# Small attentions of a four-layer kernel: scores in groups of two instead of four, other copy shares, all counters started at one

## The chip, the cores and the metric

The kernel runs on one core of one Trainium2 chip. Its time is the device time of one launch in microseconds; the number for a kernel is the median over its runs. All data are fp32. Five engines work side by side and wait for one another by semaphores: PE (TensorE, matmuls and transposes into the 8 banks of PSUM), DVE (VectorE), ACT (ScalarE), POOL (GpSimd) and SP (which issues the DMAs).

## The reference, cut to what matters

Four layers follow each other on x of 4 batches x 256 rows x 256 columns. Cross inputs come from a context of the same shape.

```
L0:  x = attn(q from ctx, k/v from ctx and x: 512 keys, 16 heads of 16; mask ADDED); rms; mlp (gelu, 1024)
L1:  twice: x += attn(layernorm(x), ctx; 16 heads of 128, one learned key); then mlp
L2:  x += attn(ln(x), ln(x); 16 heads of 16; scores * mask - 10000 * (1 - mask))      "2"
     x += attn(ln(x), ctx;   16 heads of 16; scores * mask - 10000 * (1 - mask))      "2c"
     x += mlp(ln(x))
L3:  x = layernorm(x + attn(x, ctx; 32 query heads of 8, 8 key heads; mask ADDED))
attn: softmax(q k^T / sqrt(d)) v, then an output projection
```

## The kernel before, in words

Everything is written out by hand for each engine: one function per engine lists its instructions in order, and each instruction waits for counts of semaphores that a class `Tally` computes for its stage. The stages run in this order: attention "0", mlp 0, two wide attentions, mlp 1, attention "2" (its eight parts are the four batches of self attention and the four of cross attention), mlp 2, attention "3" with the last norm.

The three small attentions share one plan, the class `Small`. A part (one batch) of stage "0" has 32 units, of stage "2" 16 units and of stage "3" 32. A unit is one head (in stage "0" half its queries) with 128 x 512 scores, which fill one bank. Each engine loops over slots; slot s is where unit s enters:

- PE at slot s: at the first slot of a quad of four units, the scores of all four (`scores`, L518). Head j of the quad has its 16 (or 8) columns in rows 32j to 32j+31 of the array, so each of these matmuls uses 32 rows, and four of them stand next to each other in the four row strips. Banks 0 to 3 hold one unit each. Then, lagging, come the transposes of the exponentials of unit s-4 or s-5 into banks 4 and 5, the product with v of a quad (`times_v`, bank 6), and one of the other jobs of the part: projections of q, k, v for the next part, transposes of reciprocals, the output projection y, and the transposes of the normed rows (`turn_rows`, L464). Those other jobs all use bank 7, one after the other, and each waits until the one before it has been taken out.
- DVE at slot s: `maxima(s)` adds the additive mask, scales and finds the negated maximum (one 512 wide instruction in stage "0", two of 256 in the others). In stage "2" (`kinds="mult"`) a 512 wide multiplication by the mask, `times_mask` (L1103), stands before it; it also carries the scores out of PSUM, so PE may overwrite the bank as soon as it is done. After the maxima of the last unit of a quad DVE does all four multiplications of the next quad in a row. DVE further does `queries` (L1067) and `values` (L1085), the reciprocals (`invert`), `outputs` (two instructions), `add_outputs` with row statistics, `norm_rows`, and, in stages "0" and "3", some of the copies of the transposes to SBUF.
- ACT at slot s: the copy of the transposes of unit s-3 or s-4 (L896) unless DVE has it, the exponentials of unit s, the keys (`keys`), and the rows turned (L856).
- POOL does masks, powers and biases; SP issues the loads in an order written out by hand.

The places of the other jobs are set by a few numbers: `projected` gives the slot at which PE projects q, k, v; `after` the slot at which DVE takes a result out; `invert_slot` that of the reciprocals. `vector_copies` is a tuple of residues: of units mod 8 it names those whose transposes DVE copies (two of eight in stage "0", three of eight in stage "3", none in stage "2").

Semaphores start at 0. For nine of them (`STARTED`) the program adds 1 at the start, so that waits for "the one before the first" are satisfied; SP does this behind its first fourteen loads (L386).

## Time and profile before

| what | value |
|---|---|
| median of 3 runs | 1600.87 us (1599.76, 1600.87, 1607.07) |
| the profiled execution | 1607.07 us, of which the span is 1605.0 us |
| PE busy | 1493.2 us, 93% of the span |
| DVE busy | 949.4 us, 59% |
| ACT busy | 908.1 us, 57% |
| attention "0" | about 18 to 196 us of the span |
| attention "2" (all eight parts) | about 1076 to 1346 us, its units 1081 to 1330 |
| attention "3" | about 1393 to 1605 us |

In the page's 40 slices of about 40 us each, PE shows 9 (90% or more) from the second to the 27th and 7 or 8 in most of the last thirteen; DVE shows 9 in four slices of attention "2" and 4 or 5 in the wide attentions. A busy PE is not a PE at its peak. What was idle, and for whom it waited, stands in the rows further below.

### The profile page before, as it was taken

How to read it: one execution, taken by the hardware profiler on the slowest of the kernel's cores; microseconds unless marked ns; L12 is line 12 of the kernel's file. 1: busy time of each engine (PE TensorE's matmuls, PEld its weight loads, DVE VectorE, ACT ScalarE, POOL GpSimd, SP SyncE). 2: the span in 40 equal slices, each digit the busy share in tenths (PEclk: the TensorE clock that was granted, in tenths of full speed). 3: DMA queues.
4: the chain of work that ended last, by engine and by line, in shares of the span. 5: the costliest groups of instructions: out<-in, count | busy, mean ns of one | idle time of the engine just before them, and what ended most of it. 6: DMA issues, size and time to landing. Idle time of an engine off the chain costs nothing.

```text
span 1605.0 us, 28634 instructions
## 1 busy us (share of the span) xinstructions
PE 1493.2 (93%) x9824; PEld 1146.4 (71%) x9824; DVE 949.4 (59%) x3398; ACT 908.1 (57%) x2803; POOL 85.3 (5%) x89
## 2 busy tenths in 40 slices
PE   7999999999999999999999999997888879888886
PEld 5666687788787777778787878775656557755554
DVE  4777624545454455544455455238999991278885
ACT  5788824444444344444344444327888884388896
POOL 2000010000000001000000000110010010100000
PEclk9999999999999999999999999998999999999998
DMA  7000103010100101001010000010001000000000
GB/s 283 2 2 2 62 1 118 1 47 15 47 15 1 61 1 60 1 1 60 1 61 1 1 0 1 1 53 1 2 1 41 8 8 7 0 2 8 21 2 14
DMA packets 10878, 40.64 MB, mean 25 GB/s; under 512 B 2416, under 2 KB 2672, under 8 KB 8688
## 3 DMA queue, kind: packets, MB, share of 16 engines
q1 hardware_dynamic: 10736, 38.82, 6.8%
q8 instruction: 80, 1.31, 0.3%
q14 instruction: 62, 0.51, 0.1%
HBM read 37.77 MB, written 1.05 MB: 24 GB/s over the span
## 4 chain that ended last, share of the span: by engine, by line
PE 68%; DVE 11%; ACT 6%; issue 5%; DVEq 0%; POOLq 0%; POOL 0%; ACTq 0%
PE bank L726 7%; PE bank L707 7%; PE bank L740 7%; PE bank L699 7%; PE bank L686 7%; PE bank L689 7%; PE bank L666 5%; PE bank L655 5%; PE bank L715 4%; PE bank L545 3%; DVE probs L1121 3%; ACT probs L888 3%; DVE probs L1103 3%; PE bank L532 3%; DVE q_res L1067 2%
## 5 line engine op out<-in xcount | busy, mean ns | idle before, releaser
L888 ACT ACTIVATE probs<-probs,negmax 128x256 f32<-128x256 f32 (+1 forms) x640 | 346.9, 549 | 78.3 <-DVE negmax L1121 77.9
L959 ACT ACTIVATE pT<-bank 128x512 f32<-128x512 f32 x128 | 76.5, 597 | 387.8 <-PE bank L715 387.8
L545 PEld LDWEIGHTS bank<-ident,probs 128*128 128x128 f32 x1536 | 175.5, 145 | 110.6 <-issue 55.1
L545 PE MATMUL bank<-ident,probs 128*128 128x128 f32 x1536 | 232.4, 287 | 23.1 <-DVE pT L1129 12.5
L1236 DVE TENSOR_REDUCE stats<-bank 128x1 f32<-128x257 f32 x256 | 108.4, 425 | 212.4 <-PE bank L707 211.4
L1121 DVE CUSTOM_DVE_ANT_0 probs<-bank,mask_a 128x256 f32<-128x256 f32 (+1 forms) x384 | 176.2, 508 | 37.6 <-PE bank L532 33.4
L896 ACT ACTIVATE pT<-bank 128x512 f32<-128x512 f32 x304 | 178.1, 587 | 33.1 <-PE bank L545 32.9
L726 PE MATMUL bank<-pT,probs 128*128 128x256 f32 x512 | 132.6, 381 | 2.7 <-ACT pT L959 2.7
L707 PE MATMUL bank<-kT,pT 128*128 128x257 f32 x512 | 132.7, 382 | 0.6 <-ACT pT L942 0.6
L532 PE MATMUL bank<-kT,q_res 32*128 32x256 f32 (+1 forms) x1280 | 114.8, 465 | 17.0 <-DVE negmax L1121 13.8
L888 ACT ACTIVATION_READ_ACCUMULATOR probs<-probs,negmax 128x1 f32 x640 | 126.1, 197 | 0.0
L950 ACT ACTIVATE probs<-bank,stats 128x257 f32<-128x257 f32 x256 | 118.7, 474 | 3.5 <-DVE stats L1239 3.5
L726 PEld LDWEIGHTS bank<-pT,probs 128*128 128x128 f32 x512 | 95.8, 190 | 19.5 <-ACT pT L959 3.7
L707 PEld LDWEIGHTS bank<-kT,pT 128*128 128x128 f32 x512 | 96.3, 190 | 17.9 <-issue 3.2
L921 ACT ACTIVATE pT<-bank,cols 128x256 f32<-128x256 f32 x96 | 45.1, 474 | 107.7 <-PE bank L655 107.6
L1121 DVE CUSTOM_DVE_ANT_0 probs<-probs,mask_a 128x256 f32<-128x256 f32 x256 | 102.4, 451 | 0.0
L655 PE MATMUL bank<-hT,w_m 128*128 128x256 f32 x384 | 96.4, 382 | 1.3 <-DVE negmax L1121 1.3
L666 PE MATMUL bank<-w_m,pT 128*128 128x256 f32 x384 | 95.2, 379 | 0.3 <-ACT pT L921 0.3
L532 PEld LDWEIGHTS bank<-kT,q_res 32*128 32x128 f32 x1280 | 58.8, 192 | 45.4 <-issue 22.0
L1354 POOL TENSOR_TENSOR rstd<-ms,half 128x2 f32<-128x2 f32 x32 | 23.3, 729 | 1221.7 <-DVE ms L1022 1107.7
L1103 DVE TENSOR_TENSOR probs<-bank,mask_m 128x512 f32<-128x512 f32 x128 | 79.3, 681 | 9.8 <-PE bank L532 9.8
L1250 DVE TENSOR_SCALAR probs<-probs,stats 128x257 f32<-128x257 f32 x256 | 79.0, 351 | 4.5
(107 smaller groups left out, 2445.1 us busy)
## 6 DMA issues: line engine op xcount, KB each, us to landing
w_m<-in_w SPq DMA_DIRECT2D x6, 1024.0 KB, 7.1
g_qkv<-in_g SPq DMA_DIRECT2D x4, 1536.0 KB, 7.3
q_res<-in_g SPq DMA_DIRECT2D x4, 1536.0 KB, 6.3
w_qkv<-in_w SPq DMA_DIRECT2D x3, 768.0 KB, 4.3
g_bv<-in_gbv SPq DMA_DIRECT2D x8, 256.0 KB, 6.7
g_o<-in_go SPq DMA_DIRECT2D x4, 512.0 KB, 3.4
q_res<-in_go SPq DMA_DIRECT2D x4, 512.0 KB, 3.4
rows<-in_rows SPq DMA_DIRECT2D x1, 1664.0 KB, 14.0
```

What stands on the lines that cost most here:

```text
L532: last = mm(out, q_res[at, p % 2, i * c.res + r, q * P:(q + 1) * P], kT[at, p % 2, i % c.ktiles, 0:c.kv * P], start=True, stop=True)
L545: last = nc.tensor.transpose(out[:, n * P:(n + 1) * P], probs[:, u % PROBS, q * T + t * P:q * T + (t + 1) * P], ident[:, :])
L655: last = mm(bank[f % 4][:, 0:T], w_m1[:, k, f * P:(f + 1) * P], hT[:, b, k, :], start=(k == 0), stop=(k == KT - 1))
L666: last = mm(bank[4 + q][:, 0:D], h1T[:, f - 2, q * P:(q + 1) * P], w_m2[:, f - 2, :], start=(f == 2), stop=(f == FT + 1))
L686: mm(out[:, 0:T], g_qkv[g % 2][:, 1, k, h * P:(h + 1) * P], ctxT[:, b, k, :], start=(k == 0), stop=(k == KT - 1))
L707: mm(bank[q][:, 0:K1], qT1[:, n % 2, q * P:(q + 1) * P], kT1[:, n % 2, :], start=True, stop=True).then_inc(sem("b_scores"), 1)
L726: last = mm(bank[PV_BANK][:, 0:T], v1[:, u % 2, t, h * P:(h + 1) * P], pT1[:, n % 2, t, :], start=(t == 0), stop=(t == QT - 1))
L888: last = nc.scalar.activation(s, s, ACT.Exp, bias=negmax[:, u % PROBS, k:k + 1], scale=-1.0, accum_out=sums[:, tile % 2, q, j * c.res + r: ...
L896: nc.scalar.activation(pT[:, u % TURNED, :], bank[4 + u % 2][:, :], ACT.Copy).then_inc(sem("a_tout"), 1)
L950: last = nc.scalar.activation(probs1[:, n % 2, q, :], bank[q][:, 0:K1], ACT.Exp, bias=stats1[:, n % 2, 1, q:q + 1], scale=scale, accum_out ...
L1103: v.tensor_tensor(probs[:, u % PROBS, :], bank[u % QUAD][:, :], mask_m[:, mask_side(p), :], ALU.mult).then_inc(sem("a_masked"), 1)
L1121: last = v.tensor_tensor_reduce(out[:, at], src[:, at], mask_a[:, mask_side(p), at], -c.scale, HIGHEST, ALU.add, ALU.min, negmax[:, u % PR ...
```

## The change

The change touches the small attentions and the start. In stage "2" (`group=2`) PE writes the scores of two units instead of four at a time, and DVE multiplies by the mask one unit ahead of the maxima instead of four at once. `after` is now the last slot of a group for every stage. In stage "2" that moves DVE's other jobs one or two slots later, the reciprocals two slots later, ACT's keys two slots later, and PE's projections from slots 3, 6, 13 of a part to 2, 6, 14. In stages "0" and "3" the group stays four; only `norm_rows` moves, two slots later. DVE copies none of the transposes of stage "0" (before: 32 of 128) and 32 of 128 in stage "3" (before: 48). All 62 semaphores with a base now start at 1, and SP adds these 62 in front of its first load.

```diff
@@ Tally
-        self.base, self.per = {n: base.get(n, int(n in STARTED)) for n in per}, per
+        self.base, self.per = {n: base.get(n, 1) for n in per}, per
@@ Small
     def after(self, slot):
-        return slot - 1 if self.kinds == "mult" else slot | (QUAD - 1)
-
-    def invert_slot(self, tile):
-
-        return (tile + 1) * self.units // 2 + (1 if self.kinds == "mult" else 3)
+        return slot | (self.group - 1)
...
-        at = [3, 6, 13] if self.kinds == "mult" else [2, 6, 14] if len(self.loads()) == 3 else [2, 6, 14, 22, 26]
+        at = [2, 6, 14] if len(self.loads()) == 3 else [2, 6, 14, 22, 26]
...
     def by_vector(self, u):
-        return u % 8 in self.vector_copies
+        return u % QUAD in self.vector_copies
...
-    Small("0", [...], kv=4, kinds="add", scale=1.0 / 16, vector_copies=(0, 4)),
+    Small("0", [...], kv=4, kinds="add", scale=1.0 / 16),
...
-          scale=0.25, turn_lag=5, copy_lag=3, host="l21"),
+          scale=0.25, group=2, turn_lag=5, copy_lag=3, host="l21"),
...
-          scale=8.0 ** -0.5, vector_copies=(0, 3, 6), host="l3t"),
+          scale=8.0 ** -0.5, vector_copies=(0,), host="l3t"),
@@ SP, ahead of its first load
+            for name in sorted(base):
+                sp.sem_inc(sem(name), 1)
@@ PE, scores
                     if first >= QUAD:
-                        pe.wait_ge(sem(free), st.at(free, 0, first))
+                        pe.wait_ge(sem(free), st.at(free, 0, first + c.group - QUAD))
                     for part in range(QT // c.halves):
-                        for u in range(first, first + QUAD):
+                        for u in range(first, first + c.group):
...
-                    if s < c.count and s % QUAD == 0:
+                    if s < c.count and s % c.group == 0:
@@ ACT, attention
-                    for what, p in c.projected(ahead) if ahead >= 0 else []:
-                        if what[0] == "k":
-                            keys(what, p)
+                    if slot >= 1:
+                        for what, p in c.projected(slot - 1):
+                            if what[0] == "k":
+                                keys(what, p)
@@ DVE, attention
                 if c.kinds == "mult":
-                    for u in range(QUAD):
-                        times_mask(u)
+                    times_mask(0)
                 for slot in range(c.last_slot() + 1):
                     if slot < c.count:
+                        if c.kinds == "mult" and slot + 1 < c.count:
+                            times_mask(slot + 1)
                         maxima(slot)
-                        if c.kinds == "mult" and slot % QUAD == 3 and slot + 1 < c.count:
-                            for u in range(slot + 1, slot + 1 + QUAD):
-                                times_mask(u)
...
-                        if c.after(c.y_slot(p) + 1) + 2 == slot:
+                        if c.y_slot(p) + 5 == slot:
                             norm_rows(x.norm, x.b, dst)
```

PE in the middle of attention "2", at the first slots of a part, before. `bank<-kT,q_res` are scores, `ident,y_rows` the turning of normed rows, `ident,probs` transposes of the exponentials, `pT,v_two` the product with v, `hT,w_qkv` the projection of q:

```order
L532 MATMUL bank<-kT,q_res 128x256 x8
L464 MATMUL bank<-ident,y_rows 128x128 x4
L545 MATMUL bank<-ident,probs 128x128 x8
L567 MATMUL bank<-pT,v_two 32x256 x8
L545 MATMUL bank<-ident,probs 128x128 x8
L502 MATMUL bank<-hT,w_qkv 128x256 x2
L532 MATMUL bank<-kT,q_res 128x256 x8
```

The same stretch on PE with the change (all lines stand four or so lower in the file):

```order
L528 MATMUL bank<-kT,q_res 128x256 x4
L460 MATMUL bank<-ident,y_rows 128x128 x4
L541 MATMUL bank<-ident,probs 128x128 x8
L528 MATMUL bank<-kT,q_res 128x256 x4
L563 MATMUL bank<-pT,v_two 32x256 x8
L541 MATMUL bank<-ident,probs 128x128 x4
L498 MATMUL bank<-hT,w_qkv 128x256 x2
L541 MATMUL bank<-ident,probs 128x128 x4
L498 MATMUL bank<-hT,w_qkv 128x256 x2
L528 MATMUL bank<-kT,q_res 128x256 x4
```

The same eight score matmuls per four units now stand in two batches of four, with transposes on both sides of each batch, and both halves of q's projection stand ahead of the next quad's first scores.

DVE at the end of a part of attention "2", before. `probs<-bank,mask_m` is the multiplication by the mask, ISA the maxima (two and their read-outs for a unit), `recipT` and `oT` the outputs, `v_two` the values in bank 7 for which PE's turning of rows waits:

```order
L1121 ISA negmax 128x1
L1146 COPY recipT<-bank 128x256
L1150 TENSOR_TENSOR oT<-bank,recipT 128x256
L1085 TENSOR_TENSOR v_two<-bank,rows 128x8x16 x4
L1121 ISA probs,negmax<-probs,mask_a 128x256
L1121 ISA negmax 128x1
```

And with the change:

```order
L1100 TENSOR_TENSOR probs<-bank,mask_m 128x512
L1118 ISA probs,negmax<-probs,mask_a 128x256
L1118 ISA negmax 128x1
L1118 ISA probs,negmax<-probs,mask_a 128x256
L1118 ISA negmax 128x1
L1143 COPY recipT<-bank 128x256
L1147 TENSOR_TENSOR oT<-bank,recipT 128x256
L1038 TENSOR_SCALAR y_rows<-x_rows,mv,rstd 128x256 x2
L1082 TENSOR_TENSOR v_two<-bank,rows 128x8x16 x4
```

The values are taken out at slot 15 of a part instead of slot 13, behind the multiplication of the next part's first unit, and `norm_rows` (`y_rows<-x_rows`) has come to stand directly ahead of them.

## Rows read from the trace of the kernel before

**Rows 1.** Busy time by stretch, attentions "0", "2", "3": stretch, length, engines, clock.

```profile
18.00:196.00 178.00, 168.56 (x1929) 118.23 (x1929) 131.47 (x399) 144.77 (x356) 10.56 (x10) 0.99 0.11 43
1081.00:1330.00 249.00, 204.23 (x1786) 143.88 (x1782) 230.12 (x830) 203.76 (x667) 18.08 (x18) 0.93 0.04 11
1399.00:1590.00 191.00, 161.22 (x1595) 108.75 (x1588) 153.77 (x674) 165.37 (x589) 4.59 (x6) 0.95 0.03 8
```

**Rows 2.** Stretches of attention "2" between starts of PE's row turning (PE, PEld, DVE, ACT, POOL).

```profile
1081.00:1141.42 60.42, 46.87 (x402) 32.77 (x398) 52.85 (x192) 45.99 (x153) 2.40 (x3) 0.92 0.00 1
1141.42:1172.54 31.12, 26.59 (x233) 18.78 (x233) 29.52 (x107) 25.78 (x84) 2.18 (x2) 0.94 0.01 2
...
1266.23:1296.78 30.55, 25.12 (x232) 17.77 (x233) 29.78 (x107) 25.79 (x84) 3.06 (x3) 1.00 0.04 10
1296.78:1322.61 25.83, 20.31 (x192) 13.92 (x193) 24.31 (x93) 22.98 (x76) 0.87 (x2) 0.93 0.05 12
1141.42:1296.78 155.36, 130.94 (x1160) 93.12 (x1161) 148.60 (x531) 128.96 (x420) 13.49 (x13) 0.96 0.04 13
```

**Rows 3.** PE's waits in attention "2", 1081 to 1345 us: total, times, longest.

```profile
PE bank L464 <- DVE v_two L1085: 18.6, 6, 3.2
PE bank L502 <- ACT hT L856: 8.5, 5, 4.8
```

**Rows 4.** PE in order of time in attention "2": start, length, [idle before].

```profile
1156.04 1.15 PE L532 MATMUL bank<-kT,q_res 32*128 32x256 f32 x16
1157.12 1.09 PE L545 MATMUL bank<-ident,probs 128*128 128x128 f32 x8
1158.46 1.07 PE L567 MATMUL bank<-pT,v_two 128*32 128x256 f32 x16 [0.25 <-ACT pT L896]
```

**Rows 5.** Score matmuls of six quads, 1137 to 1181 us: ns min/median/max.

```profile
L532 PE MATMUL bank<-kT,q_res x96: 374/374/478, 1137.2 to 1180.4; 32*128 32x256 f32 x96
```

**Rows 6.** DVE in order of time around PE's longest wait.

```profile
1168.35 0.73 DVE L1041 TENSOR_SCALAR y_rows<-x_rows,mv,rstd 128x256 f32<-128x256 f32 x2
1169.00 0.42 DVE L1121 CUSTOM_DVE_ANT_0 probs<-probs,mask_a 128x256 f32<-128x256 f32 x1
...
1169.34 1.48 DVE L1121 CUSTOM_DVE_ANT_0 probs<-probs,mask_a 128x256 f32<-128x256 f32 x1
...
1170.75 0.41 DVE L1146 COPY recipT<-bank 128x256 f32<-128x256 f32 x1
...
1171.61 0.87 DVE L1085 TENSOR_TENSOR v_two<-bank,rows 128x128 f32<-128x128 f32 x4
```

**Rows 7.** POOL in order of time, the same moment.

```profile
1169.16 1.37 POOL L1349 TENSOR_TENSOR x_rows<-x_rows,rows 128x512 f32<-128x512 f32 x1 [3.61 <-DVE y_rows L1041]
```

**Rows 8.** Two multiplications by the mask, in order of time on DVE.

```profile
1150.54 1.27 DVE L1103 TENSOR_TENSOR probs<-bank,mask_m 128x512 f32<-128x512 f32 x2
1151.73 1.89 DVE L1067 TENSOR_SCALAR q_res<-bank,cols,marks 128x256 f32<-128x256 f32 x4
```

**Rows 9.** SP's issues at the start, in order of time.

```profile
7.09 0.66 SPq L370 DMA_DIRECT2D rows<-in_rows  x1
8.36 0.82 SPq L370 DMA_DIRECT2D w_m<-in_w  x2
```

**Rows 10.** PE's first instruction, in order of time.

```profile
6.52 2.08 PE L502 MATMUL bank<-hT,w_qkv 128*128 128x256 f32 x4 [6.52 <-DMA marks<-in_marks]
```

**Rows 11.** PE's waits in attention "0", 18 to 196 us.

```profile
PE bank L545 <- DVE pT L1129: 4.0, 6, 0.9
PE bank L532 <- DVE negmax L1121: 2.7, 6, 0.9
```

**Rows 12.** PE's waits in attention "3", 1399 to 1590 us.

```profile
PE bank L532 <- DVE negmax L1121: 11.1, 15, 2.1
PE bank L545 <- DVE pT L1129: 8.5, 6, 2.1
```

**Rows 13.** The profile page, ACT's copies of the transposes: busy us, mean ns.

```profile
L896 ACT ACTIVATE pT<-bank 128x512 f32<-128x512 f32 x304 | 178.1, 587 | 33.1 <-PE bank L545 32.9
```

More of the change, by code:

```diff
@@ L129, in after @@
     def after(self, slot):
-        return slot - 1 if self.kinds == "mult" else slot | (QUAD - 1)
-    def invert_slot(self, tile):
-        return (tile + 1) * self.units // 2 + (1 if self.kinds == "mult" else 3)
+        return slot | (self.group - 1)
     def last_slot(self):
-        return self.norm_slot(len(self.parts) - 1) | (QUAD - 1)
+        return self.after(self.norm_slot(len(self.parts) - 1))
     def loads(self):
@@ L197 @@
 SMALL = [
-    Small("0", [Part("0", b, "v0", "o0", 0, False, None, "l0") for b in range(B)], kv=4, kinds="add", scale=1.0 / 16,
-          vector_copies=(0, 4)),
+    Small("0", [Part("0", b, "v0", "o0", 0, False, None, "l0") for b in range(B)], kv=4, kinds="add", scale=1.0 / 16),
     Small("2", [Part("2", b, "v2", "o2s", 1, True, "l21", "l22") for b in range(B)]
           + [Part("2c", b, "v2c", "o2c", 0, False, "l22", "l23") for b in range(B)],
-          scale=0.25, turn_lag=5, copy_lag=3, host="l21"),
+          scale=0.25, group=2, turn_lag=5, copy_lag=3, host="l21"),
     Small("3", [Part("3", b, "v3", "o3", 1, False, "l3t", "l3") for b in range(B)], res=4, kinds="add",
-          scale=8.0 ** -0.5, vector_copies=(0, 3, 6), host="l3t"),
+          scale=8.0 ** -0.5, vector_copies=(0,), host="l3t"),
 ]
@@ L311, in stage @@
             for n, v in per.items():
-                base[n] = base.get(n, int(n in STARTED)) + turns * v
+                base[n] = base.get(n, 1) + turns * v
             return t
@@ L352, in build @@
             S[name] = norm_stage(name)
+        base["r_add"] = 1 + len(ADDED)
         def end(st, name, turns=1):
@@ L385, in _ @@
             load(rows[:, 2:, :].rearrange("p r d -> p (r d)"), a["rows"][:, 2 * D:].to_broadcast([P, (len(ROWS) - 2) * D]), "s_rows")
-            for name in STARTED:
-                sp.sem_inc(sem(name), 1)
             def mlp_weights(n):
@@ L1183, in attention @@
                     for tile in range(c.tiles):
-                        if c.invert_slot(tile) == slot:
+                        if (tile + 1) * c.units // 2 + 3 == slot:
                             invert(tile)
```

8 lines of the change are left out of this document (4 added, 4 removed).

## The prediction

> **What bounds the kernel now.** I read the busy time by stretch first, then the waits inside the stretches, and last the order of time around the longest one. The change leaves the mlps and the wide attentions as they are, so only three stretches matter [rows 1]. In attention "0" (178 us) PE is busy for 168.6 us and DVE for 131.5: PE bounds it. In attention "2" (249 us) it is the other way round: DVE 230.1, PE 204.2, ACT 203.8. In attention "3" (191 us) no engine is full: PE 161.2, DVE 153.8, ACT 165.4.
>
> Attention "2" is where the groups change. Its full parts show as five periods between two starts of PE's row turning: 155.36 us in all, 31.07 each, of which DVE is busy 29.72, PE 26.19 and ACT 25.8 [rows 2]. The reader is to see that PE has 4.9 us to spare per period and DVE 1.35. Of PE's 4.9 us, 3.1 are one wait: before the rows are turned, PE waits for DVE to take the values out of bank 7, six times, 18.6 us [rows 3]. PE can't do anything else then, since its instructions stand in one row.
>
> **Part by part: the scores of attention "2".** A score matmul uses 32 rows of the array, and the four heads of a quad run beside each other: the 16 records of a quad (each fp32 matmul gives two) last mostly 374 ns, which would be about 6 us end to end, and the whole quad is over in 1.15 us. The next instruction starts 1.08 us after the first [rows 4, 5]. So a quad is four waves of four: two halves of the queries times two records. A group of two has the same four waves, with two matmuls in each, since both halves of one head use the same row strip. It should take the same 1.08 us for half the work. A part has 8 groups instead of 4 quads, so PE gets 4 x 1.08 = 4.3 us more per part. The lower bound for a group is 0.54 us (if the two halves of a head could overlap, or a quad's cost were by matmul), which makes nothing more; the upper is 1.15. I take 1.08.
>
> Here a rule speaks against me. The Trainium skill, page "TensorEngine Tiling (Array Packing)", section "Performance Considerations" under "PSUM Bottleneck", says that tiling makes TensorE faster but not the emptying of PSUM, which may then be the bound. By that rule slower scores would hide behind DVE, and the sum below would lose its attention "2" term; the rows of this stage do show DVE fuller than PE. The question is whether PE's spare time suffices.
>
> **The wait for the values.** With the change this wait starts at the end of the scores of units 16 and 17 (counted from the part's first unit 0), because DVE does at slot 15: one multiplication by the mask (0.60 us, half of 1.19 between two starts [rows 8]), two maxima (0.34 each, so 0.7), the two outputs (0.86 from their start to that of the values), `norm_rows` (0.65) and the values (0.87, some 0.8 without the overlap) [rows 6]. That is 3.6 us, of which PE waits all if PE is the later engine. Before, the stretch from the end of norm_rows to the end of the values cost 3.1 us of PE's time, and 1.06 us of that was a maximum of 1.48 instead of 0.42 us, while POOL added its bias at 1169.16 to 1170.53 [rows 6, 7]. The maxima of this stage read two tiles of SBUF, the values one of PSUM. In the new order the values stand there, so I expect this 1.06 us back on DVE; it does not shorten the 3.6, which is counted without it.
>
> **The sum per period.** PE's work 26.19 + 4.3, plus 3.6 for the values, plus about 0.4 for the wait on ACT's hT (8.5 us over five times before, of which 4.8 once [rows 3]; the rest are up to 1.2, and PE now has one more group of scores ahead of it): 34.5 us. DVE's work of 29.7 us is shorter, so PE with that wait becomes the bound: +3.4 us for each of the five periods, 17 us. The first two parts (60.42 us) have PE busy for 46.87; with eight more groups (8.6) and its 4.8 us wait for ACT it is at 60.3, so I add 2 us for the waits that don't fit. The last part (25.83 us, PE 20.31, no projections for a next one) comes to 20.3 + 4.3 + about 3 = 27.6, +2. Attention "2" together: +21 us. Finer masks, keys two slots later and projections at 2, 6, 14 I cost at nothing: DVE still does each instruction once, and PE reaches bank 7 behind the transposes of two units, scores, the product with v and the transposes of a third, 1.09 + 1.08 + 1.07 + about 0.5 = 3.7 us [rows 4], while DVE needs 0.6 + 0.7 + 1.8 for mask, maxima and queries, and the reciprocals [rows 6, 8]. If that cover fails, 0.5 us per part and job, 12 us in all, are added.
>
> **The clock.** The last of the five periods is granted the full clock, with PE busy for 25.12 us; in the first it is 0.94, and PE busy for 26.59 [rows 2]. After more and longer waits the lower of the two levels (1.2 GHz) may come in every period, 1.5 us each. I add 1 us, and 8 at the upper end.
>
> **The start.** SP now adds 62 counts before its first load. Nine of them stand today between the issue that ends at 7.75 and the next at 8.36 us, so one costs at most 0.61 / 9 = 0.068 us [rows 9]; with a little of that for the pause between any two issues I take 0.061, and 3.8 us for 62. PE's first matmul waits for loads of that queue [rows 10] and nothing covers them, so all 3.8 are on the path; the nine removed further down hid behind loads still in flight and give nothing back. Bounds: 3.4 to 4.2.
>
> The Trainium skill, page "Advanced Engine Details and Errata", section "DMA Bandwidth Details", gives a semaphore increment of about one cycle on this chip. By that the 62 would cost nothing and the sum would be 4 lower; the row has the instruction on SP at 0.06 us.
>
> **Copies and norm_rows in attentions "0" and "3".** ACT takes 32 copies more in "0" and 16 in "3", at 0.587 us each [rows 13], about 0.5 beside the next instruction: 16 and 8 us. ACT is busy 144.8 of 178 and 165.4 of 191 us [rows 1], so there is room on average, but in quads without projections ACT will be late. For "3" I count two thirds of the 8 us, +5; for "0", where PE with 168.6 us stays above ACT's 144.8 + 16, only the first and last part, which have fewer projections, +3. Against it stand PE's waits for DVE: 4.0 + 2.7 us in "0" and 11.1 + 8.5 in "3" [rows 11, 12]. Copies by DVE are behind most of the 12.5 us, and `norm_rows` ahead of a quad's last maxima behind some of the 11.1. DVE loses 32 and 16 copies (512 wide, as the multiplications of 0.6 us [rows 8]), and `norm_rows` goes behind the last maxima, ahead of nothing that PE waits for in "3". I expect 3 us back in "0" and 5 in "3", so zero together, with -16 (most of the 26.3 us gone, 10 paid on ACT) and +12 (nothing back, 60% of 23 paid) as ends.
>
> **The sum.** 21 + 1 + 3.8 + 0 = 26 us on the profiled execution's 1607.07 us, 1633. That execution is 6.2 us above the median of the runs shown; the rest of the runs are at 1600.9 and 1599.8. Against the median I forecast 1600.9 + 26 = 1627 us, 1.6% slower.
>
> **Rivals.**
>
> PE's spare time suffices. For it: PE's 26.19 + 4.3 = 30.5 is below 31.07, and the present wait of 3.1 us might shrink to the rest as DVE gets 1.06 us back. Against it: the wait follows from the order on DVE, not from PE's idleness. It decides if the wait falls under 0.6 us. Then attention "2" stays and only the start counts: 1605 us, within what can be told from no change.
>
> Faster, by a DVE that has been emptied. For it: the 26.3 us of PE's waits for DVE in "0" and "3", and 1.06 us of DVE time per part in "2", about 7. Against it: what leaves DVE there, ACT must do. It decides if a group of two costs PE under 0.8 us, so that attention "2" is bound by DVE still and gains up to 7, while "0" and "3" give 16. Then 1600.9 + 3.8 - 7 - 16 = 1582 us.
>
> PE and DVE take turns in attention "2". Each group of scores waits for DVE or lets it wait, because only two units are ahead where four were. For it: DVE's queries (1.8 us) and values now stand behind a mask that itself waits for scores. Against it: a bank is freed three units ahead. With 0.5 us for each third group (6 x 8 x 0.5 = 24 us less what is counted, about +16) and the lower clock in every period (+7) it is 1627 + 23 = 1650 us.
>
> **How the numbers follow.** Forecast 60%, turns 25%, PE's spare time 9%, faster 6%. The range reaches down to 1608, where half of the attention "2" term is gone with 9 us less in "0" and "3", and up to 1652, where the turns are in full. A measurement of this kernel can tell 0.5%, 8 us, from no change. Slower by more than that: the forecast and the turns but for their low tail, 0.85; within it 0.09; faster 0.06.
>
> **What would show it.** The first matmul near 10.3 us instead of 6.5 shows the start. In attention "2" periods of 34 to 35 us, with score groups of about 1.1 us, PE busy near 30.5 and a wait for the values of 3.5 us or more, and DVE down from 96% to 86%, show the main term. Groups of 0.6 us, or periods at 31 us, would make it wrong. In "0" and "3" the copies by DVE should be gone or fewer, PE's waits for them too, and the stretches should keep their length within 5 us; a "3" shorter by 10 would show that I sized DVE's part too low.

## The result, and the profile after

| kernel | median us | runs | against before, same chip | 95% interval |
|---|---|---|---|---|
| the change | 1649.95 | 4 (1646.79 to 1652.70) | 1.0305 | 1.028 to 1.0331 |

The change makes the kernel 3.05% slower, 49 us, on a kernel before that measured 1600.62 us beside it. The forecast was 1627 us with a range of 1608 to 1652: the sign and the range held, but 23 of the 49 us were not in the sum, and the number is the one that the "take turns" rival gave. The profiled execution took 1648.13 us, of which the span is 1645.7.

The page of the changed kernel, sections 1, 2 and two groups of section 5:

```profile
PE 1533.1 (93%) x9824; PEld 1169.4 (71%) x9824; DVE 913.1 (55%) x3350; ACT 928.9 (56%) x2851; POOL 83.5 (5%) x89
...
PE   7999999999999999999999999988888888978886
...
PEclk9999999999999999999999999999898899999999
...
L892 ACT ACTIVATE pT<-bank 128x512 f32<-128x512 f32 x352 | 210.1, 598 | 82.5 <-PE bank L541 81.6
...
L1100 DVE TENSOR_TENSOR probs<-bank,mask_m 128x512 f32<-128x512 f32 x128 | 88.1, 689 | 54.7 <-PE bank L528 52.3
```

PE is 40 us busier than the 1493.2 of before and still at 93%, although it issues the same matmuls. ACT has its 48 copies more (352 against the 304 of [rows 13]). DVE's masks now wait 52.3 us for scores of PE. The three slices with a clock of 8 (from 1152, 1234 and 1275 us) lie in attention "2".

Stretches of attention "2" between starts of the row turning, the answer to [rows 2] (start:end, length, then busy us and count of PE, PEld, DVE, ACT, POOL, granted clock, DMA share, GB/s):

```profile
1145.71:1184.47 38.76, 33.51 (x233) 23.25 (x233) 28.49 (x107) 26.25 (x84) 1.97 (x3) 0.85 0.00 1
...
1145.71:1335.46 189.75, 163.51 (x1161) 114.15 (x1161) 143.62 (x531) 131.20 (x420) 12.15 (x14) 0.87 0.04 12
1335.46:1366.45 30.99, 24.52 (x200) 17.07 (x201) 25.25 (x97) 24.88 (x82) 1.25 (x3) 0.89 0.02 4
```

A period is 37.95 us (189.75 / 5) where it was 31.07. PE is busy for 32.70 of it and idle for 5.25, DVE is busy for 28.72 and idle for 9.2: neither is full. The granted clock is 0.87 where it was 0.96.

PE's waits in those five periods, with the one that ends where the first period starts, the answer to [rows 3] (for whom: total us, times, longest):

```profile
PE bank L460 <- DVE v_two L1082: 27.3, 6, 4.6
PE bank L563 <- DVE oT L1147: 2.6, 5, 0.5
PE bank L581 <- ACT kT L871: 0.9, 5, 0.2
```

PE and then DVE in order of time around one of these waits (start, length, what; the bracket is the idle time before it):

```profile
1216.94 1.13 PE L528 MATMUL bank<-kT,q_res 32*128 32x256 f32 x8
...
1222.63 1.11 PE L460 MATMUL bank<-ident,y_rows 128*128 128x128 f32 x4 [4.56 <-DVE v_two L1082]
```

```profile
1217.61 0.69 DVE L1100 TENSOR_TENSOR probs<-bank,mask_m 128x512 f32<-128x512 f32 x1
...
1218.89 0.69 DVE L1100 TENSOR_TENSOR probs<-bank,mask_m 128x512 f32<-128x512 f32 x1
...
1220.18 0.43 DVE L1143 COPY recipT<-bank 128x256 f32<-128x256 f32 x1
...
1220.71 0.42 DVE L1147 TENSOR_TENSOR oT<-bank,recipT 128x256 f32<-128x256 f32 x1
1221.05 0.73 DVE L1038 TENSOR_SCALAR y_rows<-x_rows,mv,rstd 128x256 f32<-128x256 f32 x2
1221.69 0.88 DVE L1082 TENSOR_TENSOR v_two<-bank,rows 128x128 f32<-128x128 f32 x4
```

These eight lines show PE's wait. PE ends the scores of units 16 and 17 at 1218.07. The mask of unit 16, which needs them, starts at 1218.89, since DVE is still at the maxima of unit 14. From there to the next part's rows PE waits for DVE's whole chain: mask, two maxima, outputs, `norm_rows`, values. From 1218.89 to the end of the values at 1222.57 are 3.7 us, and 0.8 us come from DVE being late. The row turning after the wait takes 1.11 us.

The other half of the loop stands behind the wait. One period earlier PE comes out of it at 1184.47, and its second group of scores takes 2.08 us instead of 1.13. DVE has run out of scores meanwhile. First PE, then DVE:

```profile
1187.22 2.08 PE L528 MATMUL bank<-kT,q_res 32*128 32x256 f32 x8
```

```profile
1189.33 0.69 DVE L1100 TENSOR_TENSOR probs<-bank,mask_m 128x512 f32<-128x512 f32 x1 [3.63 <-PE bank L528]
```

PE's first matmul, the answer to [rows 10]:

```profile
10.19 2.08 PE L498 MATMUL bank<-hT,w_qkv 128*128 128x256 f32 x4 [10.19 <-DMA marks<-in_marks]
```

### The profile page after: what moved, and what is told of

Read it like the earlier page. It is cut to its first block, busy times and chain, and to the rows that moved or that the text cites. A ratio compares the mean times of both kernels' runs of the same rounds, so it can differ in the third digit from the quotient of the medians.

```text
span 1645.7 us, 28655 instructions
## 1 busy us (share of the span) xinstructions
PE 1533.1 (93%) x9824; PEld 1169.4 (71%) x9824; DVE 913.1 (55%) x3350; ACT 928.9 (56%) x2851; POOL 83.5 (5%) x89
## 4 chain that ended last, share of the span: by engine, by line
PE 78%; ACT 10%; DVE 6%; issue 5%; DMA 0%; SPq 0%; POOL 0%; DVEq 0%; POOLq 0%; ACTq 0%
PE bank L541 7%; PE bank L722 7%; PE bank L703 7%; PE bank L736 7%; PE bank L695 7%; PE bank L682 7%; PE bank L685 7%; ACT probs L884 6%; PE bank L662 5%; PE bank L651 5%; PE bank L528 5%; PE bank L711 3%; PE bank L563 3%; ACT pT L892 3%; PE bank L498 2%
## 5 line engine op out<-in xcount | busy, mean ns | idle before, releaser
L956 ACT ACTIVATE pT<-bank 128x512 f32<-128x512 f32 x128 | 76.4, 597 | 388.0 <-PE bank L711 388.0
L541 PE MATMUL bank<-ident,probs 128*128 128x128 f32 x1536 | 241.3, 288 | 33.1 <-ACT pT L892 21.6
L892 ACT ACTIVATE pT<-bank 128x512 f32<-128x512 f32 x352 | 210.1, 598 | 82.5 <-PE bank L541 81.6
L528 PE MATMUL bank<-kT,q_res 32*128 32x256 f32 (+1 forms) x1280 | 150.8, 457 | 4.2 <-DVE q_res L1064 2.3
L884 ACT ACTIVATION_READ_ACCUMULATOR probs<-probs,negmax 128x1 f32 x640 | 131.1, 205 | 0.0
L1100 DVE TENSOR_TENSOR probs<-bank,mask_m 128x512 f32<-128x512 f32 x128 | 88.1, 689 | 54.7 <-PE bank L528 52.3
L528 PEld LDWEIGHTS bank<-kT,q_res 32*128 32x128 f32 x1280 | 80.0, 189 | 40.5 <-issue 28.4
L1118 DVE CUSTOM_DVE_ANT_0 probs<-probs,mask_a 128x256 f32<-128x256 f32 x256 | 98.9, 426 | 0.0
## 6 DMA issues: line engine op xcount, KB each, us to landing
rows<-in_rows SPq DMA_DIRECT2D x1, 1664.0 KB, 14.5
```

The lines of the kernel that those rows point to most:

```text
L528: last = mm(out, q_res[at, p % 2, i * c.res + r, q * P:(q + 1) * P], kT[at, p % 2, i % c.ktiles, 0:c.kv * P], start=True, stop=True)
L541: last = nc.tensor.transpose(out[:, n * P:(n + 1) * P], probs[:, u % PROBS, q * T + t * P:q * T + (t + 1) * P], ident[:, :])
L884: last = nc.scalar.activation(s, s, ACT.Exp, bias=negmax[:, u % PROBS, k:k + 1], scale=-1.0, accum_out=sums[:, tile % 2, q, j * c.res + r: ...
L892: nc.scalar.activation(pT[:, u % TURNED, :], bank[4 + u % 2][:, :], ACT.Copy).then_inc(sem("a_tout"), 1)
L1118: last = v.tensor_tensor_reduce(out[:, at], src[:, at], mask_a[:, mask_side(p), at], -c.scale, HIGHEST, ALU.add, ALU.min, negmax[:, u % PR ...
```

## The experiments

Every kernel was timed against the kernel before on its own chip. All are the kernel before with a part of the change, or the changed kernel with a part altered. "First to last maximum" is the time from DVE's first to its last maximum of a stage.

**The three small parts.** The 62 counters ahead of the first load alone:

```diff
-            for name in STARTED:
-                sp.sem_inc(sem(name), 1)
+            for name in sorted(base):
+                sp.sem_inc(sem(name), 1)
```

> The kernel before with only the counters changed: all 62 at one, added by SP ahead of its first load. Theory: PE's first matmul starts 3.4 to 4.2 us later (at about 10.2 us of the span instead of 6.5), and the kernel takes 3.4 to 4.2 us more. Rival by one cycle per count: no change.

Measured 1605.15 us, 1.0025 [1.0014, 1.0036], +4.0. PE's first matmul and, by its own queue, SP's first load, in order of time:

```profile
10.43 2.07 PE L505 MATMUL bank<-hT,w_qkv 128*128 128x256 f32 x4 [10.43 <-DMA marks<-in_marks]
```

```profile
4.36 0.38 SPq L372 DMA_DIRECT2D w_qkv<-in_w  x1
```

The first load starts at 4.36 us; in the trace of before it was 0.72. So one count costs 0.059 us, and the first matmul comes 3.9 us later. The trace of this kernel (span 1602.3 us) also serves below as one of before that is nearer to the median than the 1605.0 of the first profile. Stage "3" takes 186.4 us from first to last maximum in it, against 188.3 in the first profile.

The copies alone:

```diff
-    Small("0", [...], kv=4, kinds="add", scale=1.0 / 16, vector_copies=(0, 4)),
+    Small("0", [...], kv=4, kinds="add", scale=1.0 / 16),
-          scale=8.0 ** -0.5, vector_copies=(0, 3, 6), host="l3t"),
+          scale=8.0 ** -0.5, vector_copies=(0, 4), host="l3t"),
```

> The kernel before with only the copy shares changed: no copies of transposes by DVE in attention 0 (32 before), 32 in attention 3 (48 before). Predicted for this with norm_rows together: 0 between -16 and +12 us. Theory A, ACT is late in quads without projections: attention 0 +1 to +3 us, attention 3 +2 to +5, kernel 1604 to 1609. Theory B, PE's waits for DVE's copies (12.5 us) go and ACT has the room: attention 0 -1 to -3, attention 3 -2 to -5, kernel 1594 to 1599.

Measured 1611.15 us, 1.0065 [1.0048, 1.0082], +10.4: more than either theory had. Stage "3" is 192.0 us long, 5.6 more. Stage "3" with some 4 us around it as one stretch, and PE's waits there, first with the counters alone, then with the copies moved:

```profile
1398.00:1588.00 190.00, 160.54 (x1600) 108.63 (x1598) 153.68 (x672) 165.87 (x593) 4.59 (x6) 0.95 0.03 9
1397.00:1593.00 196.00, 165.01 (x1593) 109.50 (x1586) 143.01 (x657) 172.78 (x605) 4.59 (x6) 0.93 0.03 8
```

```profile
PE bank L548 <- ACT pT L899: 7.1, 17, 0.8
PE bank L535 <- DVE negmax L1124: 10.4, 15, 2.1
```

```profile
PE bank L544 <- ACT pT L895: 13.2, 29, 0.8
PE bank L531 <- DVE negmax L1120: 6.2, 5, 2.1
```

PE waits 6.1 us more for ACT and 4.2 less for the maxima, so its waits explain only 2 of the 5.6 us. The larger part is PE's own work: it is busy for 165.0 us instead of 160.5, at a granted clock of 0.93 instead of 0.95. The rest of the 10 us are 1.1 us in stage "0", and 1.4 and 1.3 us behind the last units of the two stages.

`norm_rows` two slots later in stages "0" and "3" alone:

```diff
-                        if c.after(c.y_slot(p) + 1) + 2 == slot:
+                        if (c.after(c.y_slot(p) + 1) + 2 if c.kinds == "mult" else c.y_slot(p) + 5) == slot:
```

> The kernel before with norm_rows two slots later in attentions 0 and 3, behind the last maxima of a quad; nothing else. Theory B: PE's waits for the maxima in attention 3 shrink by about 1.7 us in three parts; attention 3 is 3 to 6 us shorter, attention 0 unchanged to 1 us shorter, kernel 1595 to 1599 us. Theory A, the wait only moves: both within 1 us, kernel 1600 to 1603 us.

Measured 1596.49 us, 0.9975 [0.9966, 0.9984], -4.0. Stage "3" is 183.0 us long, 3.4 less. PE's wait for the maxima there falls from the 10.4 us above by 7.8, and its wait for ACT rises from 7.1 by 4.8:

```profile
PE bank L532 <- DVE negmax L1121: 2.6, 7, 0.6
PE bank L545 <- ACT pT L896: 11.9, 20, 1.6
```

So the norm gives 4 and the copies take 10. With the whole change stage "3" is 186.0 us long, nearly as before: there the two cancel.

**What a batch of two costs.** The quad's scores in the order units 0, 1 and then 2, 3, with nothing between:

```diff
-                    for part in range(QT // c.halves):
-                        for u in range(first, first + QUAD):
+                    n = 2 if c.kinds == "mult" else QUAD
+                    for part, u in [(part, u) for g in range(0, QUAD, n) for part in range(QT // c.halves)
+                                    for u in range(first + g, first + g + n)]:
```

> The kernel before, but PE writes the same quad's scores in attention 2 as two batches of two heads, one behind the other; nothing else differs (masks, places, copies, start stay). Theory of the waves: a batch of two takes as long as one of four, about 1.08 us from start to start, so PE gets 4.3 us more per part; PE's 26.2 + 4.3 + its wait for the values of about 3.1 us make periods of 33.5 to 35 us instead of 31.07, and the kernel takes 1600.6 + 17 to 32 = 1618 to 1633 us. Rival, PE's spare time suffices: periods stay at 31 to 31.6, kernel 1600 to 1605 us.

Measured 1601.98 us, 1.0004 [0.9994, 1.0014]: the theory was at 1618 to 1633 and missed. The scores of a quad in order of time:

```profile
1155.79 1.16 PE L534 MATMUL bank<-kT,q_res 32*128 32x256 f32 x16
```

The quad takes the same 1.16 us as before (1.15 in [rows 4]). The second pair of heads runs in the other two row strips and beside the first, so this kernel doesn't price a batch that stands alone. It tells only that the order within a quad is free.

Batches kept apart by transposes need another kernel. Groups of two, with masks one unit ahead, are the first half of the change in stage "2", and here every other job keeps its place:

```diff
+                    n = 2 if c.kinds == "mult" else QUAD
-                        pe.wait_ge(sem(free), st.at(free, 0, first))
+                        pe.wait_ge(sem(free), st.at(free, 0, first + n - QUAD))
-                        for u in range(first, first + QUAD):
+                        for u in range(first, first + n):
...
-                    if s < c.count and s % QUAD == 0:
+                    if s < c.count and s % (2 if c.kinds == "mult" else QUAD) == 0:
...
+                        if c.kinds == "mult" and slot + 1 < c.count:
+                            times_mask(slot + 1)
                         maxima(slot)
-                        if c.kinds == "mult" and slot % QUAD == 3 and slot + 1 < c.count:
-                            for u in range(slot + 1, slot + 1 + QUAD):
-                                times_mask(u)
```

> The kernel before with only the groups of attention 2 changed: scores two at a time, masks one unit ahead of the maxima. All other places (values at slot 13, norm_rows, reciprocals, keys, projections at 3, 6, 13), copies and start as before. Theory that the groups themselves cost (waves on PE, 4.3 us per part, and PE as the new bound): periods 34 to 36 us instead of 31.07, kernel 1601.5 + 20 to 33 = 1621 to 1634 us. Rival, the later places cost and the groups are hidden by DVE: periods under 32.5 us, kernel under 1611 us.

Measured 1603.96 us, 1.0017 [1.0004, 1.003]. The five periods as one stretch (columns as above), and PE in order of time around the values:

```profile
1141.38:1293.68 152.30, 144.14 (x1160) 101.65 (x1161) 146.97 (x531) 129.79 (x420) 11.70 (x13) 1.00 0.04 14
```

```profile
1200.04 1.13 PE L533 MATMUL bank<-kT,q_res 32*128 32x256 f32 x8
1202.29 0.66 PE L464 MATMUL bank<-ident,y_rows 128*128 128x128 f32 x4 [1.12 <-DVE v_two L1086]
```

This is the run that decides most. A group of two takes 1.13 us, as I had reckoned, and PE's work per period rises to 28.83 us, 3.7 more than the 25.12 at the same full clock in [rows 2]. Yet the period is 30.46 us, *shorter* than 31.07, and the kernel as a whole is at most 0.3% slower. DVE is busy for 29.39 of the period. The extra work fits into time in which PE had waited, most of it for the values: that wait is now at most 1.12 us instead of 3.2. Two things were changed here together, the groups and the order of the masks, and the next run parts them.

The same extra batches with the masks still four in a row: PE writes the scores of two units, then one unit's transposes, then the other two.

```diff
-                        scores(s)
+                        scores(s, 0, 2 if c.kinds == "mult" else QUAD)
...
                         transposes(s - c.turn_lag)
+                    if s < c.count and s % QUAD == 0 and c.kinds == "mult":
+                        scores(s, 2, QUAD)
```

> The kernel before; in attention 2 PE writes two of a quad's scores, then does the transposes of one unit, then writes the other two. Masks stay four in a row and all places stay. This doubles the number of batches of scores with other work between them, and moves nothing else by more than 1.6 us. If a batch of two costs as much as one of four (1.08 us), PE busy rises from 26.2 to 30.5 us per period; with the wait for the values (3.1) it would be the bound: periods 33 to 35 us, kernel 1613 to 1630 us. Rival, DVE stays the bound and PE's waits shrink by as much: PE busy at 30.5 and periods at 31 to 31.7, kernel 1601 to 1606 us. Second rival, a batch of two costs half: PE busy at 26 to 27.

Measured 1622.07 us, 1.0131 [1.0114, 1.0148], +21, as the first theory had it. The five periods, and in them DVE's largest wait:

```profile
1143.54:1313.36 169.82, 159.55 (x1160) 108.32 (x1161) 149.10 (x531) 132.78 (x420) 12.76 (x13) 0.92 0.04 12
```

```profile
DVE probs L1105 <- PE bank L532: 14.7, 19, 1.9
```

Periods of 33.96 us, though the values are at slot 13 as before. DVE, which takes four masks in a row, waits 2.9 us per period for scores, where it waited 0.6. The clock has a share in it: the first period, at the full clock, takes 32.08 us, the other four, at 0.90, take 34.4. The same added batches cost 21 us here and next to nothing with the masks one unit ahead. Whether PE's added work is paid depends on what DVE does meanwhile.

**What the changed kernel pays for.** First with quads again, all else changed:

```diff
-          scale=0.25, group=2, turn_lag=5, copy_lag=3, host="l21"),
+          scale=0.25, group=4, turn_lag=5, copy_lag=3, host="l21"),
```

> The changed kernel with groups of four in attention 2 again: scores of a quad together, but still masks one unit ahead, the jobs of DVE behind the last unit of the group, projections at slots 2, 6, 14, keys late, start with 62 counts. Theory of the waves: most of the loss goes; PE busy falls from 32.7 to about 27 per period, the wait for the values stays at about 4.5 us, periods 31 to 33 us instead of 38, kernel 1605 to 1618 us. Rival, masks one unit ahead and late jobs are what costs (PE and DVE take turns): periods stay at 35 or more, kernel over 1628 us.

Measured 1654.44 us, 1.0331 [1.0308, 1.0354]. A miss, and a telling one: the theory had 1605 to 1618. The five periods, then PE's largest waits in them:

```profile
1152.01:1343.29 191.28, 138.35 (x1161) 96.92 (x1161) 144.08 (x531) 129.65 (x420) 12.15 (x14) 0.89 0.04 12
```

```profile
PE bank L460 <- DVE v_two L1082: 22.6, 6, 3.8
PE bank L528 <- DVE probs L1100: 14.5, 10, 2.2
```

PE is busy for 27.67 us per period, 5 less than with groups of two, and the period is no shorter (38.26). The run has a flaw: quads need all four masks done, masks one unit ahead end them late, and that is the new wait of 14.5 us. So the run doesn't say what the groups cost in the changed kernel. It says that 5 us less work of PE alone shorten nothing there: PE waits for them instead.

Then the values earlier: projected at slot 12 and not 14, `norm_rows` ahead of them at slot 13.

```diff
-        at = [2, 6, 14] if len(self.loads()) == 3 else [2, 6, 14, 22, 26]
+        at = [2, 6, 12] if self.kinds == "mult" else [2, 6, 14] if len(self.loads()) == 3 else [2, 6, 14, 22, 26]
...
-                        if c.y_slot(p) + 5 == slot:
+                        if c.y_slot(p) + (3 if c.kinds == "mult" else 5) == slot:
```

> The changed kernel with two numbers of attention 2 altered: v projected at slot 12 of a part instead of 14 (so DVE takes the values out at slot 13), and norm_rows at slot 13 instead of 15, so that PE's row turning at slot 16 finds both done. Theory of waves plus wait plus clock: the wait of 4.6 us falls under 1, and with it the lower clock behind it (2.2 us per period); periods 31 to 33 us instead of 38, kernel 1650 - 6 x 5 to 7 = 1608 to 1620 us. Rival, the turns between PE and DVE at each group cost it: periods fall by less than 3 us, kernel over 1632 us.

Measured 1632.71 us, 1.0176 [1.0137, 1.0215]: 17 us faster than the change, but a miss. The theory had 1608 to 1620 us; the result has the numbers that I had set down for the rival, turns between PE and DVE (over 1632 us, periods shorter by less than 3 us). The five periods:

```profile
1149.60:1324.60 175.00, 155.68 (x1163) 107.72 (x1161) 143.75 (x531) 130.45 (x421) 12.26 (x14) 0.95 0.04 12
```

A period is 35.0 us. The wait for the values is gone. In its place PE waits, in the same bank 7, for y, which DVE takes out at slot 11 while the values' projection now stands at 12:

```profile
PE bank L513 <- DVEq L1158: 10.5, 5, 2.1
```

Then the clock: six matmuls of no use, on data that is at hand, ahead of the row turning. They keep PE at work within the wait, which stays.

```diff
+                        if c.kinds == "mult" and p >= 0 and s + 2 < c.count:
+                            pe.wait_ge(sem("a_masked"), st.at("a_masked", 0, s))
+                            for _ in range(6):
+                                mm(bank[2][:, 0:T], ident[:, :], ctxT[:, 0, 0, :], start=True, stop=True)
                         free(c.use("n", p))
```

> The changed kernel with six extra matmuls of 128 x 256 (no result is used; they write a bank of scores that is free then) on PE in attention 2 ahead of each wait for the values, about 2.6 us of work inside a wait of 4.6. Theory that the clock falls because PE waits so long: the granted clock stays at 1.0 in the periods, each is about 2.2 us shorter, kernel about 1637 us. Rival, the clock falls for another reason or its fall costs nothing on the path: periods of 38 us or more, kernel 1650 us or more.

Measured 1637.36 us, 1.0229 [1.0199, 1.0258]. The five periods, and PE in order of time at the wait:

```profile
1148.51:1326.35 177.84, 161.13 (x1221) 113.33 (x1221) 143.62 (x531) 130.96 (x420) 12.15 (x14) 1.00 0.04 13
```

```profile
1215.37 2.86 PE L602 MATMUL bank<-ctxT,ident 128*128 128x256 f32 x12 [0.28 <-DVE probs L1104]
...
1219.65 0.66 PE L460 MATMUL bank<-ident,y_rows 128*128 128x128 f32 x4 [1.42 <-DVE v_two L1086]
```

With 2.86 us of added work in every period the kernel is 12.6 us faster, since the clock stays at 1.00 and the row turning takes 0.66 us where it took 1.11. A period is 35.57 us against 37.95: the lower level of the clock (1.2 of 2.4 GHz for a while behind each wait) cost 2.4 us per period. The pause itself is the same 4.56 us as in the change, 0.28 + 2.86 + 1.42.

**Which of the places.** On top of the groups, only DVE's other jobs taken out at the end of a group, one or two slots later, with `norm_rows` at slot 15 instead of 12:

```diff
-        return slot - 1 if self.kinds == "mult" else slot | (QUAD - 1)
+        return slot | (1 if self.kinds == "mult" else QUAD - 1)
...
-                        if c.after(c.y_slot(p) + 1) + 2 == slot:
+                        if (c.y_slot(p) + 5 if c.kinds == "mult" else c.after(c.y_slot(p) + 1) + 2) == slot:
```

> The kernel with groups of two alone, plus one change in attention 2: DVE takes results out of bank 7 and does the outputs at the odd last slot of a group (slots 5, 7, 11, 15 of a part instead of 3, 5, 10, 13) and norm_rows at slot 15 instead of 12. Theory that the late takeouts are the loss: PE's wait before the turning of rows grows from 1.1 to about 4.5 us, the clock falls behind it, periods 36 to 39 us instead of 30.5, kernel 1638 to 1655 us. Rival, the other places (projections at 2, 6, 14, keys and reciprocals two slots later) are the larger part: kernel under 1625 us.

Measured 1652.4 us, 1.0315 [1.0301, 1.0329], periods of 37.5 to 40.3 us. PE's largest wait in them:

```profile
PE bank L464 <- DVE v_two L1086: 19.4, 5, 4.2
```

This alone costs 48 us over the groups and brings back the wait for the values. On top of the groups, the other half: projections at 2, 6 and 14, keys and reciprocals two slots later. The takeouts follow the projections by the rule of before, so q is taken out at slot 2 instead of 3 and the values at 14 instead of 13:

```diff
-        return (tile + 1) * self.units // 2 + (1 if self.kinds == "mult" else 3)
+        return (tile + 1) * self.units // 2 + 3
-        at = [3, 6, 13] if self.kinds == "mult" else [2, 6, 14] if len(self.loads()) == 3 else [2, 6, 14, 22, 26]
+        at = [2, 6, 14] if len(self.loads()) == 3 else [2, 6, 14, 22, 26]
...
-                    for what, p in c.projected(ahead) if ahead >= 0 else []:
+                    for what, p in c.projected(slot - 1) if slot >= 1 else []:
```

> The kernel with groups of two alone, plus the other places of the change in attention 2: projections at slots 2, 6, 14 of a part instead of 3, 6, 13, keys and reciprocals two slots later; takeouts one slot ahead of the group's end as before and norm_rows at slot 12. Theory that the late takeouts are the loss: periods within 1.5 us of 30.5, kernel 1602 to 1612 us. Rival: over 1625 us.

Measured 1631.71 us, 1.0189 [1.0175, 1.0203], a miss: I had expected it near the kernel before. DVE now waits for PE's projection of q, which it meets one slot too early, and PE for the values:

```profile
DVE q_res L1068 <- PE bank L502: 13.4, 5, 3.3
```

```profile
PE bank L464 <- DVE v_two L1086: 14.8, 5, 3.0
```

The halves cost 48 and 28 us over the groups. Both together, with the copies, counters and norm in them, the change stands 46 us over the groups. Each half mixes a place of before with one of the change, so each has collisions of its own and they don't add up. What they do show is that each kind of move is enough to bring a long wait back, and that this wait grows with the slot at which DVE takes the values out: 1.12 us at slot 13 (groups), 3.0 at slot 14 (this run), 3.8 to 4.2 at slot 15 (takeouts) and 4.56 at slot 15 with everything.

**A version that beats both.** The groups and masks of the change, the old places, `norm_rows` late in stages "0" and "3" as in the change, and in stage "2" one slot later, between the outputs and the values. On top of the kernel with the groups alone:

```diff
-                        if c.after(c.y_slot(p) + 1) + 2 == slot:
+                        if c.y_slot(p) + (3 if c.kinds == "mult" else 5) == slot:
```

> The kernel with groups of two alone, with norm_rows two slots later in attentions 0 and 3 (worth 4 us by itself) and in attention 2 at slot 13, between the outputs and the values, so that POOL's bias behind it runs beside DVE instructions that read PSUM and not beside a maximum with two operands in SBUF (1.48 instead of 0.42 us). Theory: the long maximum is gone, PE's wait of 1.1 us before the turning too, periods 29.4 to 29.9 us instead of 30.5, kernel 1589 to 1594 us. Rival, the 1.06 us only move to another DVE instruction: periods 30.5, kernel 1597 to 1600 us.

Measured 1586.13 us (1585.92 to 1590.92), 0.9911 [0.9898, 0.9924]: 0.9% faster than before, and 3 us below what I had set down. The five periods, DVE at the end of a part, POOL beside it and PE behind:

```profile
1135.43:1284.30 148.87, 144.13 (x1161) 101.66 (x1161) 143.67 (x531) 129.87 (x422) 11.71 (x14) 1.00 0.05 14
```

```profile
1193.38 0.73 DVE L1042 TENSOR_SCALAR y_rows<-x_rows,mv,rstd 128x256 f32<-128x256 f32 x2
1194.02 0.87 DVE L1086 TENSOR_TENSOR v_two<-bank,rows 128x128 f32<-128x128 f32 x4
1194.81 0.68 DVE L1104 TENSOR_TENSOR probs<-bank,mask_m 128x512 f32<-128x512 f32 x1
```

```profile
1194.18 1.27 POOL L1348 TENSOR_TENSOR x_rows<-x_rows,rows 128x512 f32<-128x512 f32 x1 [4.68 <-DVE y_rows L1042]
```

```profile
1194.95 0.66 PE L464 MATMUL bank<-ident,y_rows 128*128 128x128 f32 x4 [0.42 <-DVE v_two L1086]
```

A period is 29.77 us, PE busy for 28.83 and DVE for 28.73. POOL's bias, which `norm_rows` releases, now runs beside the values and a mask and no longer beside a maximum. The longest maximum of the five periods takes 0.42 us; it was 1.48 before [rows 6] and 1.12 with the groups alone. PE waits 0.42 us for the values where it waited up to 3.2.

## Why the prediction was right in sign and 23 us short

For the comparison "before" is the trace with the counters alone, less its start: a span of 1602.3 - 3.9 = 1598.4 us, 47.3 below the span with the change (the medians lie 49 apart). Attention "2" in it, between starts of the row turning as in [rows 2]:

```profile
1082.86:1141.55 58.69, 45.55 (x402) 31.89 (x399) 52.85 (x192) 45.83 (x153) 2.35 (x3) 0.94 0.01 1
1141.55:1296.24 154.69, 129.09 (x1161) 91.82 (x1161) 148.59 (x531) 128.92 (x420) 13.11 (x13) 0.97 0.04 13
1296.24:1322.27 26.03, 20.31 (x193) 13.89 (x193) 24.32 (x93) 22.98 (x76) 0.87 (x2) 0.93 0.05 12
```

The stages share the 47.3 us as follows.

| term | predicted us | measured us |
|---|---|---|
| start | +3.8 | +3.7 (first matmul 6.52 to 10.19) |
| first two parts of "2" | +2 | +2.7 (58.69 to 61.44) |
| five periods | +17, clock +1 | +35.1 (154.69 to 189.75) |
| last part of "2" | +2 | +5.0 (26.03 to 30.99) |
| the rest, with copies and `norm_rows` of "0" and "3" | 0 | about +1 |

**Start: right.** 0.059 us for one count against my 0.061, all of it on the path. The Trainium skill's figure in "Advanced Engine Details and Errata", section "DMA Bandwidth Details", of about one cycle for an increment would have made this 4 us less. The measurement disagrees with it for counts that SP issues one behind the other.

**Copies and norm: right in sum, wrong in size.** In the change they come to about +1 where I said 0. But alone the copies cost 10.4 us and the norm gives 4.0. I had taken 8 as the price of the copies, 3 + 5, with gains of 8 against it. What I had not counted are 4.5 us of PE's work at the lower clock in "3" and 1.3 to 1.4 us behind the last units of each stage. That the two fit together so closely is partly luck.

**A group of two: the size was right, the place in the sum was not.** I put 4.3 us per period on PE; the runs show 3.7 (28.83 against 25.12 at full clock) and 1.13 us for a group. But the step "PE with that wait becomes the bound" adds this to the path in full. The kernel with the groups alone pays it and runs at 30.46 us a period. The rule that I weighed, from the Trainium skill's "TensorEngine Tiling (Array Packing)", section "Performance Considerations", holds there: slower scores hide behind DVE. It does not hold with the change, where the values are taken out at slot 15, nor in the run with the masks four in a row (33.96 us a period), where they are at slot 13.

**The later places: costed at next to nothing, and they are the cause.** I had the wait for the values at slot 15 in my sum, 3.6 us, but only as 0.5 more than the 3.1 of before; the other moves I put at nothing. With the groups and the old places the wait is 1.12 us, so the places cost 3.4 us of waiting per period and what follows from it. The comparison of the groups (wait 1.12 us, slot 13) with the other places on top (3.0 at slot 14), the takeouts (up to 4.2 at slot 15) and the change (4.56) shows that it hangs on DVE's place for the values. At slot 15 they stand behind the mask of unit 16, whose scores PE writes directly ahead of its wait, so PE's wait can't be shorter than DVE's chain of 3.7 us from that mask on, whatever PE does. At slot 13 the masks ahead of them need scores written long before. The fallback that I named, 12 us for all late jobs, was far too small: each half of the moves alone costs about 28 us or more. The values' place is not all of it: with the values and `norm_rows` at slot 13 the changed kernel is still at 1632.71 us, in part by a wait for y that this run brought with it. How much of the 43 us in stage "2" each place has is open. The halves don't add up, and old quads with the old masks and the new places were not run.

**The wait: mis-sized, 3.6 against 4.56.** The instructions from the mask to the values take 3.7 us, as I had added them up. I assumed a DVE that is idle when the scores come; it is one maximum pair behind, 0.8 us. With the outputs (0.5) and keys (0.2), waits that I had not counted, and without the 0.4 for hT that I had, PE waits for 5.25 us per period against my 4.0.

**The clock: the largest mis-sized term.** The 17 us missed in the five periods are 11 of PE's busy time (32.70 a period against my 30.5) and 6 of its waits (5.25 against 4.0). The busy time is long by the clock: at the full clock the same work takes 28.83 (the kernel with the groups alone). I had 0.2 us per period for it, and 1.5 at the upper end. The run with matmuls in the wait puts what it costs on the path at 2.4, 12 us in all. The rows from which I sized it came from periods with waits of up to 3.2 us, in some of which the clock stayed at 1.00; with a wait of up to 4.56 us in each period it was 0.85 to 0.92 in all five.

**The last part, +5.0 against +2.** At its end PE waits not for values but for `norm_rows`, which now stands at slot 15 instead of 12. That wait was 2.46 us with the counters alone and is 3.6 us longer with the change:

```profile
1366.45 1.09 PE L460 MATMUL bank<-ident,y_rows 128*128 128x128 f32 x4 [6.05 <-DVE y_rows L1038]
```

I had about 3 for it. Its clock is 0.89, where it was 0.93.

**The rival "take turns" (1650 us)** gave the right time, and in part by a right reason; the exact number is luck. Its 7 us of clock were real and came to more. Small waits of PE at the groups are not in the trace: outside the values, PE waits for 0.7 us per period. But turns there are. PE waits once per part for DVE, and behind it DVE waits three times for PE's scores, 42.7 us in 15 waits of the five periods:

```profile
DVE probs L1100 <- PE bank L528: 42.7, 15, 4.3
```

"PE's spare time suffices" is what happened in the kernel with the groups alone, and "faster" is near what the best version shows (1586 against my 1582). But I had tied "faster" to a group of less than 0.8 us, and it came with groups of 1.13 us once the places were kept.

## What to carry to other kernels

Price an added instruction and a moved one differently: added work on an engine that waits once per period may cost nothing, while a job moved two slots later costs nothing only if what stands ahead of it needs nothing that the waiting engine has just made, and if the waiting engine has work of its own for as long. So look up, for each result for which the bottleneck waits, the last instruction ahead of it on its engine that itself depends on the bottleneck. And where a change lengthens PE's wait, price the clock from the work of PE behind a wait of that length, not from the mean of the stretch, and leave the range wide: the longest wait alone did not order the clocks of these runs.

## What the hardware did that I had not expected

- Two batches of two heads in neighbouring row strips, issued one behind the other, take 1.16 us for the quad, as one interleaved batch does, though one batch alone takes 1.13. Batches on different strips run beside each other.
- PE's granted clock was 1.00 over all five periods where its longest wait was 1.12 us (the groups) or filled (the run with added matmuls), and 0.87 where each period had one of 4.56 us. The longest wait alone doesn't tell the clock, though: it was 0.92 in the run with the split quad (waits up to 2.0 us), 0.90 with the other places (3.0), and 0.93 with the takeouts (4.2). Behind the wait of 4.56 us four row turnings took 1.11 us instead of 0.66, and 2.86 us of useless matmuls put into it made the period 2.4 us shorter.
- POOL's bias of 1.37 us stretched a DVE maximum with both inputs in SBUF from 0.42 to 1.48 us [rows 6, 7], and left the values and the mask, which read PSUM, at their 0.87 and 0.68. The Trainium skill's "GPSIMD Engine Reference", section "Specifications", tells of contention with DVE instructions that have two SBUF inputs; the traces agree. Moving `norm_rows` by one slot was enough to get 0.7 us per period over the kernel with the groups.
